# Switch feed-forward with gated inputs and PSUM accumulation over four batches; bidirectional attention's loops written out

**Profiler page.** One profiled execution on the slowest core, in us unless ns is written; L12 is line 12 of the kernel. 1 busy time (PEld: TensorE's weight loads), 2 busy tenths in 40 slices (PEclk: granted clock), 3 DMA queues, 4 the chain that ended last, 5 costly groups with the idle time before them and its releaser, 6 DMA issues. The chain is left out here.

```text
span 2614.1 us, 57565 instructions
## 1 busy us (share of the span) xinstructions
PE 2394.8 (92%) x19853; PEld 1823.5 (70%) x19853; DVE 2092.8 (80%) x4399; ACT 1724.4 (66%) x4448; POOL 695.6 (27%) x895
## 2 busy tenths in 40 slices
PE   5976799999999946999999999698999999999798
PEld 3663477777777624677777777496777777776798
DVE  4457888888888778888888888578888888887766
ACT  2420377777777723677777777424777777776797
POOL 2000233333333101333333332254333333331000
PEclk9988899999999967999999999798999999999899
DMA  5620323323332201323323332103233233321100
GB/s 148 211 86 5 68 72 92 81 64 87 81 84 55 58 9 37 79 71 92 81 64 86 81 85 66 41 0 74 67 93 81 69 82 82 87 51 35 75 1 14
DMA packets 69849, 182.64 MB, mean 70 GB/s; under 512 B 14232, under 2 KB 41228, under 8 KB 69100
## 3 DMA queue, kind: packets, MB, share of 16 engines
q1 hardware_dynamic: 69584, 179.23, 27.7%
HBM read 71.34 MB, written 0.82 MB: 28 GB/s over the span
## 5 line engine op out<-in xcount | busy, mean ns | idle before, releaser
L937 DVE TENSOR_REDUCE attn_mx<-attn_pmax 100x1 f32<-100x484 f32 (+1 forms) x2304 | 1403.5, 653 | 238.6 <-PE attn_pmax L737 225.1
L1063 ACT ACTIVATE attn_pbuf<-attn_sc 128x400 f32<-128x400 f32 x2304 | 1048.6, 512 | 187.8 <-PE attn_sc L758 183.2
L737 PE MATMUL attn_pmax<-attn_T,attn_R 96*100 96x484 f32 (+1 forms) x2304 | 941.8, 411 | 2.3 <-ACT all_xnT L206 1.8
L758 PE MATMUL attn_sc<-attn_R,attn_T 100*128 100x400 f32 (+1 forms) x2304 | 818.4, 370 | 0.9 <-ACT attn_pbuf L1063 0.9
L737 PEld LDWEIGHTS attn_pmax<-attn_T,attn_R 96*100 96x100 f32 x2304 | 387.4, 169 | 169.7 <-DVE attn_mx L937 95.4
L758 PEld LDWEIGHTS attn_sc<-attn_R,attn_T 100*128 100x128 f32 (+1 forms) x2304 | 421.1, 184 | 89.1 <-ACT attn_pbuf L1063 28.5
L778 PE MATMUL attn_acc<-attn_pbuf,all_vaug 128*32 128x200 f32 x9312 | 477.3, 337 | 2.4 <-ACT attn_pbuf L1063 1.8
L778 PEld LDWEIGHTS attn_acc<-attn_pbuf,all_vaug 128*32 128x32 f32 x9312 | 261.9, 109 | 171.0 <-issue 98.0
L1139 POOL TENSOR_TENSOR attn_clo<-all_cT,attn_chi 128x362 fp32r<-128x362 f32 (+1 forms) x174 | 168.1, 966 | 369.5 <-ACT attn_chi L1025 369.2
L1133 POOL TENSOR_TENSOR attn_R<-attn_ms,all_mask 4x400 fp32r<-4x400 f32 x192 | 164.2, 855 | 271.9 <-ACT attn_ms L1052 268.5
L1125 POOL TENSOR_TENSOR attn_hl<-attn_qb,attn_hl 32x100 fp32r<-32x100 f32 x192 | 75.9, 395 | 588.4 <-ACT attn_hl L1046 588.2
(11 more groups left out here) (337 smaller groups left out, 3056.0 us busy)
## 6 DMA issues: line engine op xcount, KB each, us to landing
attn_T<-attn_khi SPq DMA_DIRECT2D x384, 180.5 KB, 3.8
all_cT<-in_ctxT SPq DMA_DIRECT2D x64, 722.0 KB, 4.2
attn_T<-attn_klo SPq DMA_DIRECT2D x192, 180.5 KB, 3.9
bidaf_cN<-in_ctx SPq DMA_DIRECT2D x16, 704.0 KB
ffn_w<-in_L_fc1T SPq DMA_DIRECT2D x1, 2048.0 KB, 7.8
ffn_w<-in_L_fc2T SPq DMA_DIRECT2D x1, 2048.0 KB, 12.1
ffn_bias<-in_L_bias SPq DMA_DIRECT2D x1, 1024.0 KB
all_X<-in_x SPq DMA_DIRECT2D x1, 800.0 KB
```

Of the source, the lines that this page charges most:

```text
L737: nc.tensor.matmul(pmax[0:S, k % MR, 0:MC[c]], R[0:KROWS, g, h, :], T[0:KROWS, par, g, at:at + MC[c]], start=True, stop=True).then_inc(max ...
L758: nc.tensor.matmul(sc[0:n, t % SR, 0:GQ], T[0:SROWS, par, g, t * P:t * P + n], R[0:SROWS, g, :, :].rearrange("p h s -> p (h s)"), start=Tr ...
L937: dve.tensor_reduce(mx[:, sp, h, c:c + 1], pmax[0:S, k % MR, 0:MC[c]], AX.X, ALU.max)\
L1063: act.activation(pbuf[:, place(g, t // 2), t % 2, :], sc[:, t % SR, 0:GQ], ACT.Exp)\
```

**Old kernel.**

| what | value |
| --- | --- |
| median of 3 runs | 2615.95 us (2613.77 to 2619.77) |
| time of the profiled execution | 2615.96 us |
| span of its profile | 2614.1 us |
| TensorE matmul busy | 2394.8 us (92%) |
| VectorE busy | 2092.8 us (80%) |
| ScalarE busy | 1724.4 us (66%) |
| mean granted TensorE clock | 0.95 of full speed |

**Task.**

```python
# _L0_xattn_ref: bidirectional attention of x (c) with the context (q)
s = (c @ w_c + b_c)[:, :, None] + (q @ w_q + b_q)[:, None, :] + cq
a = jax.nn.softmax(s, axis=2)
c2q_att = jnp.einsum('bcq,bqd->bcd', a, q)
b_att = jax.nn.softmax(jnp.max(s, axis=2), axis=1)
q2c_att = jnp.einsum('bc,bcd->bd', b_att, c)[:, None, :]
z = jnp.concatenate([c, c2q_att, c * c2q_att, c * q2c_att], axis=-1) @ W_l.T + b_l
...
# _L0_ffn_ref: switch feed-forward
logits = xt @ wg
probs = jax.nn.softmax(logits, axis=-1)
mask = jax.nn.one_hot(jnp.argmax(probs, axis=-1), Ee, dtype=xt.dtype)
locations = jnp.cumsum(mask, axis=0) - mask
mask = mask * (locations < C).astype(xt.dtype)
gate = jnp.sum(probs * mask, axis=-1)
...
exp_in = jnp.einsum('tec,th->ech', dispatch, xt)
exp_out = jnp.einsum('ech,efh->ecf', exp_in, W) + b[:, None, :]
out = jnp.einsum('tec,ecf->tf', combine, exp_out)
```

**Modification.** The switch feed-forward now works on groups of four batches (GT = 400 columns) with the width on the partitions. For each group and expert a matmul with a 0/1 matrix spreads that expert's gates (split in two fp32r parts that add up to the fp32 value) over 128 partitions, VectorE multiplies the transposed input by them, and a matmul with the expert's weights adds to one PSUM bank over the 8 experts. The gated biases are added by one more matmul. ScalarE copies the bank out, TensorE transposes it back in four pieces, and one VectorE addition per group brings it to x. The hardware loops of the bidirectional attention and of its output phase become Python loops, so that their instructions are written out.

```diff
@@ bidaf_attention_phase, bidaf_output_phase: all eight loops, on SyncE, TensorE, VectorE and ScalarE
-            with pe.Fori(0, B // 2) as it:
+            for it in range(B // 2):
                 for par in range(2):
...
@@ switch_ffn
-        bias = a.sb("bias", [P, B, D])
+        bias = a.sb("bias", [2 * E, D])
+        pick = a.sb("pick", [P, E, P], F32R)
+        ghl = a.sb("ghl", [S, B, 2 * E], F32R)
+        gT = a.sb("gT", [2 * E, B, S], F32R)
+        xg = a.sb("xg", [P, XR, GT])
+        oT = a.sb("oT", [P, 2, GT])
...
         @block.tensor
         def _(pe):
+            def turn_gates(i):
+                for b in range(BG):
+                    tr = nc.tensor.transpose((p_r, p_loc)[i % 2][0:2 * E, b * S:(b + 1) * S],
+                                             ghl[:, BG * i + b, :].bitcast(F32), m.ident[0:S, 0:S])
+                tr.then_inc(gT_psum, 1)
+            def spread_gate(N):
+                i, e = divmod(N, E)
+                if e == 0:
+                    pe.wait_ge(gT_ready, i + 1)
+                if N >= 2:
+                    pe.wait_ge(gated, N - 1)
+                nc.tensor.matmul(p_g[:, N % 2, 0:GT], pick[0:2 * E, e, :],
+                                 gT[:, group(i), :].rearrange("g b s -> g (b s)"), start=True, stop=True)\
+                    .then_inc(gate_psum, 1)
+            def expert(N):
+                i, e = divmod(N, E)
+                if e == 0 and i >= 2:
+                    pe.wait_ge(o_copied, i - 1)
+                pe.wait_ge(gated, N + 1)
+                nc.tensor.matmul(p_o[:, i % 2, 0:GT], WT[:, e * D:(e + 1) * D], xg[:, N % XR, :],
+                                 start=(e == 0), stop=False).then_inc(up_done, 1)
+            def biases(i):
+                nc.tensor.matmul(p_o[:, i % 2, 0:GT], bias[:],
+                                 gT[:, group(i), :].bitcast(F32).rearrange("g b s -> g (b s)"),
+                                 start=False, stop=True).then_inc(o_psum, 1)
+            def turn_output(i):
+                pe.wait_ge(o_copied, i + 1)
...
+                for b in range(BG):
+                    tr = nc.tensor.transpose(p_x[0:S, i % 2, b * D:(b + 1) * D], oT[:, i % 2, b * S:(b + 1) * S],
+                                             m.ident[:])
+                tr.then_inc(x_psum, 1)
...
-            with pe.Fori(0, B // 2) as it:
-                for par in range(2):
-                    b = 2 * it + par
-                    pe.wait_ge(xb_ready, b + 1)
-                    pe.wait_ge(added, b + 1)
-                    for i in range(2):
-                        nc.tensor.matmul(p_y[par][0:S, 4 * i:4 * i + 4, :].rearrange("p e d -> p (e d)"),
-                                         xb[:, par, :], WT[:, i * BANK:(i + 1) * BANK], start=True, stop=True)
-                    nc.tensor.matmul(p_z[par][0:S, 0:D], gT[:], bias[:, bass.ds(b, 1), :].rearrange("p b d -> p (b d)"),
-                                     start=True, stop=True).then_inc(y_psum, 1)
+            turn_gates(0)
+            turn_gates(1)
+            pe.wait_ge(pick_ready, 1)
+            spread_gate(0)
+            spread_gate(1)
+            for N in range(GROUPS * E):
+                i, e = divmod(N, E)
+                expert(N)
+                if N + 2 < GROUPS * E:
+                    spread_gate(N + 2)
+                if e == 0 and i + 2 < GROUPS:
+                    pe.wait_ge(gT_ready, i + 1)
+                    turn_gates(i + 2)
+                if e == E - 1:
+                    biases(i)
+                if e == 2 and i > 0:
+                    turn_output(i - 1)
+            turn_output(GROUPS - 1)
...
         @block.scalar
+            def gates_copy(i):
...
+            def output_copy(i):
...
+                act.activation(oT[:, i % 2, :], p_o[:, i % 2, 0:GT], ACT.Copy).then_inc(o_copied, 1)
...
         @block.vector
+            chain.after(dve.tensor_copy(ghl[:, :, 0:E], gates[:]))
+            dve.tensor_tensor(ghl[:, :, E:2 * E], gates[:], ghl[:, :, 0:E], ALU.subtract).then_inc(gates_split, 1)
+            def weigh(N):
+                i, e = divmod(N, E)
+                dve.wait_ge(gate_psum, N + 1)
+                if N >= XR:
+                    dve.wait_ge(up_done, N - XR + 1)
+                dve.tensor_tensor(xg[:, N % XR, :], m.xnT[:, group(i), :].rearrange("p b s -> p (b s)"),
+                                  p_g[:, N % 2, 0:GT], ALU.mult).then_inc(gated, 1)
+            def add_to_x(i):
+                dve.wait_ge(x_psum, i + 1)
+                x = m.X[:, BG * i + 1:BG * (i + 1) + 1, :]
+                dve.tensor_tensor(x, x, p_x[0:S, i % 2, :].rearrange("p (b d) -> p b d", b=BG), ALU.add)\
+                   .then_inc(x_added, 1)
+            for N in range(GROUPS * E):
+                i, e = divmod(N, E)
+                weigh(N)
+                if e == 5 and i > 0:
+                    add_to_x(i - 1)
+            add_to_x(GROUPS - 1)
-            with dve.Fori(0, B // 2) as it:
-                for par in range(2):
-                    b = 2 * it + par
-                    dve.wait_ge(y_psum, b + 1)
-                    combine(dve, m, gates, b, p_y[par][0:S, :, :], p_z[par][0:S, 0:D], prod, red, mix, 3 * b)\
-                        .then_inc(added, 1)
```

More of the change, by code:

```diff
@@ L299, in _ @@
         def _(sp):
-            with sp.Fori(0, B // 2 - 1) as it:
+            for it in range(B // 2 - 1):
                 for par in range(2):
@@ L416, in _ @@
             exponentials(0, 0)
-            with act.Fori(0, B // 2) as it:
+            for it in range(B // 2):
                 for par in range(2):
@@ L490, in _ @@
             parts(1, 1)
-            with dve.Fori(0, B // 2 - 1) as it:
+            for it in range(B // 2 - 1):
                 for par in range(2):
@@ L510, in _ @@
             parts(1, 1)
-            with act.Fori(0, B // 2 - 1) as it:
+            for it in range(B // 2 - 1):
                 for par in range(2):
@@ L1203, in router_logits @@
     mm.then_inc(done, 1)
[L1206 to L1215, removed]
 def switch_ffn(nc, m):
@@ L1224, in switch_ffn @@
         a = Scope(nc, ctx, "ffn0")
+        GROUPS = B // BG
+        XR = 3
         wg = a.sb("wg", [P, E])
         WT = a.sb("WT", [P, E * D])
-        bias = a.sb("bias", [P, B, D])
+        bias = a.sb("bias", [2 * E, D])
         before = a.sb("before", [S, S])
+        pick_raw = a.sb("pick_raw", [P, E, P])
+        pick = a.sb("pick", [P, E, P], F32R)
         lg = a.sb("lg", [S, B, E])
@@ L1236, in switch_ffn @@
         gate = a.sb("gate", [S, B])
[L1237 to L1241, removed]
+        xg = a.sb("xg", [P, XR, GT])
+        oT = a.sb("oT", [P, 2, GT])
+        loaded, pick_loaded = a.sems("loaded pick_loaded")
         def prefetch(sp):
-            for dst, name in ((wg[:], "L0_wg"), (WT[:], "L0_WT"), (bias[:], "L0_bias"), (before[:], "before")):
-                sp.dma_start(dst, m.d[name]).then_inc(loaded, 16)
+            for dst, src in ((wg[:], m.d["L0_wg"]), (before[:], m.d["before"]), (WT[:], m.d["L0_WT"]),
+                             (bias[0:E, :], m.d["L0_bias"][0:E, 0, :]), (bias[E:2 * E, :], m.d["L0_bias"][0:E, 0, :])):
+                sp.dma_start(dst, src).then_inc(loaded, 16)
+            sp.dma_start(pick_raw[:], m.d[f"pick{E}"]).then_inc(pick_loaded, 16)
         layernorm_phase(nc, m, "ln1", prefetch=prefetch)
@@ L1249, in switch_ffn @@
         p_loc = a.psum("p_loc", [P, BANK])
[L1250 to L1253, removed]
+        p_g = a.psum("p_g", [P, 2, BANK])
+        p_o = a.psum("p_o", [P, 2, BANK])
@@ L1254, in switch_ffn, with group @@
+        p_x = a.psum("p_x", [P, 2, BANK])
+        (logits, own, shifted, ex_ready, oh_ready, loc_psum, gates_split, pick_ready, gT_psum, gT_ready, gate_psum,
+         gated, up_done, o_psum, o_copied, x_psum, x_added) = a.sems(
+             "logits own shifted ex_ready oh_ready loc_psum gates_split pick_ready gT_psum gT_ready gate_psum "
+             "gated up_done o_psum o_copied x_psum x_added")
         block = ctx.enter_context(nc.Block())
         wide = [S, B, E]
+        def group(i):
+            return slice(BG * i, BG * (i + 1))
@@ L1257, in _ @@
         @block.tensor
         def _(pe):
-            pe.wait_ge(loaded, 64)
+            def turn_gates(i):
[12 more added lines that the diff above has]
+                    .then_inc(gate_psum, 1)
@@ L1260, in _ @@
+            def turn_output(i):
+                pe.wait_ge(o_copied, i + 1)
+                if i >= 2:
+                    pe.wait_ge(x_added, i - 1)
+                for b in range(BG):
+                    tr = nc.tensor.transpose(p_x[0:S, i % 2, b * D:(b + 1) * D], oT[:, i % 2, b * S:(b + 1) * S],
+                                             m.ident[:])
+                tr.then_inc(x_psum, 1)
+            pe.wait_ge(loaded, 80)
             router_logits(pe, nc, m, p_r, wg[:], logits)
@@ L1266, in _ @@
                              start=False, stop=True).then_inc(loc_psum, 1)
```

(42 more changed lines are left out.)

**Forecast.** The prediction took VectorE to set the pace of the 65 us switch feed-forward; 19 us saved there, 2 us from earlier issues and 2 us from the output loop gave 2616 - 23 = 2593 us, within 2585 to 2602.

**After the run.** About level: a run takes 0.44% more time than it did.

The changed kernel is slower, by 0.4%. Its median is 2631.23 us over 16 runs (2620.27 to 2636.5), against 2616.16 us before over 16 runs (2613.77 to 2619.77); the ratio of the comparison is 1.0044 with a 95% interval of 1.0034 to 1.0054. Its times fall in two groups: six runs between 2620.3 and 2621.0 us, ten between 2631.2 and 2636.5 us. The profiled execution, 2620.35 us, belongs to the first.

The account below looks back on a forecast made before the run.

Parts of the forecast that it names:

- The old pace: Switch feed-forward: VectorE sets the pace with its 1.89 us reduction per batch, against 1.93 us of matmul records; the reduction goes.
- A start at the lower clock 2 us.: Switch feed-forward, first items: starting with TensorE at its lower clock adds 2 us to the stage.
- 1.0 us for an item.: Switch feed-forward, each of 32 group-and-expert items: gate matmul at most 0.34 us, expert 0.68 us, multiply overlapped; 32 us altogether.
- The sum of the stage: Switch feed-forward, gates to first attention matmul: 32 us of items plus smaller terms, 46 us against 65, 19 us less.
- The loops: Bidirectional attention: 2 us from earlier issues, 2 us from the output loop; 0.97 us idle read as the context's transfer.
- The way to slower: Denser TensorE work or fetching written-out instructions costs the remaining 2,300 us one per cent, about 2621 us; slower 0.03.

**Why the prediction was wrong.**

The main cause of the measured slowdown is TensorE's clock. The new gate matmuls stream only 16 rows, where the experts' stream 128, and in the stream that they make together the clock stays at 0.50 of full speed: in the profiled execution from 215 to 263 us, though TensorE was busy all the time. With nothing changed but the gate and bias matmuls padded with zeros to 128 rows, the kernel took 2589.8 us in place of 2631.2 us. Of these 41 us some 31 are the clock and 10 are weight loads that nothing hides.

The prediction was 2593 us, within 2585 to 2602. Its steps:

- **The old pace.** It took VectorE, with its reduction over the experts, for what sets the old loop's pace, and the reduction for removable. That held: VectorE's busy time fell by 39 us, and in the changed kernel its multiply ends 0.95 us before the next gate matmul starts. (The four records counted for a batch on TensorE leave out the two of the gated bias, 0.38 us more; TensorE still had slack.)
- **"A start at the lower clock 2 us."** This is the step that failed, and the whole sign with it. Two microseconds fit only a clock that rises some microseconds after TensorE becomes busy, as it did in the old loop: busy from 215.83 us, a clock of 0.59 from 221 to 222 us and of 1.00 from then on. In the profiled execution it rose 50 us after the first gate matmul (212.8 and 263 us); five more of the 16 runs took the same time, and the other ten, which have no trace but a lower mean clock (0.935 to 0.938 against 0.941 to 0.943), took 10 us and more longer. With the gate and bias matmuls over 128 rows and a 16-row matmul of only 4 columns ahead of each gate matmul, an item took 1.25 us, as much as the changed kernel's at the full clock, but the clock rose after 5 us, and the kernel took 2600.15 us. So the low clock costs 2631.2 - 2600.2 = 31 us in the median run and 20 us in the profiled one. Three runs of a kernel with the 16-row matmuls unchanged, and 13 extra matmuls ahead of them that keep TensorE busy, took 2599.1 to 2600.9 us, which agrees; the other seven took 2632 us and more.
- **"1.0 us for an item."** Mis-sized. At the full clock it measured 1.24 us. Each item changes the row count twice, from 128 to 16 and back, and at each change the weight load stands bare, started 0.07 us before the running matmul ends: (1.24 - 0.85) / 2 = 0.19 us each at the full clock, where the load's own shortest record is 0.18 us. With 128 rows in the gate and bias matmuls an item took 0.85 us where it waited for nothing, and 1.05 us behind an addition to x. Bare loads cost 2600.2 - 2589.8 = 10.4 us. The prediction priced the gate matmul by another layer's, 128 by 128 at 0.34 us, and didn't see that the new one is 16 by 128.
- **The sum of the stage.** 46 us were forecast from the gates to the attention's start. With 128 rows it was 41.5 us, with the bare loads put back by the small 16-row matmuls 52.2 us, as the change was made 71.8 us in the profiled execution. So the sum was near for a kernel with 128 rows, which at 2589.8 us lies within the forecast range, and not for the one that was changed.
- **The loops.** 4 us were forecast, half in the attention from earlier DMA issues and half in the output phase. Written out alone they brought 3.9 us (2612.72 against 2616.62 us); in the profiled executions 2.4 us of it came before the attention's last transpose (155.50 to 153.06 us) and the rest behind. The prediction took the 0.97 us of idle time between two batches for the context's transfer and not for a loop's cost. That isn't borne out: the idle time is gone with the loops written out. SyncE now issues the transposed context 1.13 us behind the batch's rows, where it was 1.65 us at a loop's end. That accounts for 0.52 us of it at most; the rest stays open.
- **The way to slower** that it named, a cost of one per cent on the remaining 2,300 us, didn't happen: that part took 2334.2 us before and 2336.0 us after.

The profile's busy share doesn't tell the clock: 5.00 of 5.00 us busy went with a clock of 0.50 (after the change, 220 to 225 us), and 3.17 of 5.00 us with 1.00 (before it, 240 to 245 us). What moved the rise from 263 to 221 us was 128 rows in the gate and bias matmuls. By what mechanism the rows act on the clock, and why a change between 16 and 128 rows leaves 0.19 us of weight load bare, no run shows.

Where the clock came back adds to this. Four traces show its rise behind a stream of 16-row matmuls, and each time it comes behind a stretch without one. As the change was made, and with nine extra matmuls ahead, it rose at 263 and 245 us, behind the four output transposes and an expert's matmul. With the feed-forward's part alone, and with 13 extra matmuls ahead, it rose at 296 and 293 us, behind the last two experts' matmuls, which have no gate matmul between them. But the same transposes at 241 us didn't raise it in the changed kernel, so such a stretch isn't enough by itself.

The four 16-row bias matmuls aren't what keeps the clock from rising early: the first of them starts at 232.6 us, when the clock had been low for 20 us of items, and with 128 rows the clock was full by 221 us, before the first bias matmul at 225.6 us. Whether they have a part later on isn't shown.

Not settled: why the clock rises at 263 us in some runs and, by their times, later in others, and why three runs of ten took the time of a full clock when it was full at the start. Nor was it tried how many rows, between 16 and 128, are enough.

**What to carry to other kernels.**

A matmul over few rows wasn't cheaper here than one over 128 rows, and beside full matmuls it was dearer (1.24 us an item against 0.85 us): pad the contraction with zeros to 128 rows where the buffers allow it, above all in a stage that starts at the lower clock. When work moves from VectorE to TensorE, price the new TensorE work at both clocks, and look at the partition count of each new matmul and not only at its columns. Where a kernel's times fall in two groups, compare the granted clock stage by stage before looking for a change of work.

**What the runs showed of the hardware.**

- TensorE stayed at half its full clock while it was busy all the time: with the feed-forward's part alone for 75 us and more (0.50 in every stretch from 215 to 290 us, TensorE busy for all of each from 220 us on).
- Rows of zeros were enough for the clock: 112 of the 128 rows in the padded gate matmul are zero, and the clock was full 6 us after the first of them (214.65 and 221 us).
- Between matmuls of 128 rows and 400 columns the next weights were loaded under the running one (a load started 0.50 us before its end, 0.85 us an item); with 16 rows in the gate matmul, both weight loads around it stood bare (started 0.07 us before, 1.24 us an item).
- A matmul of 4 columns over 16 rows, put ahead of a gate matmul of 128 rows, lengthened an item from 0.85 to 1.25 us, though it streams next to nothing.
- The moment of one rise was worth much: the execution with a full clock from 245 us on took 9 us less than that with one from 263 us on.
